# Filling in other work when banks are scarce, and one bank for the 128-key maxima of four heads

### Which function is being tuned?

```python
xn = _layernorm(x)                          # x: (4, 1024, 256), 16 heads of 16
q, k = rope(split_heads(xn @ Wq.T + bq)), rope(split_heads(xn @ Wk.T + bk))
v = split_heads(xn @ Wv.T + bv)
att = jnp.einsum('bhqd,bhkd->bhqk', q, k) / math.sqrt(16)
att = jnp.where(jnp.tril(ones(1024, 1024)), att, -jnp.inf)
y = jnp.einsum('bhqk,bhkd->bhqd', softmax(att), v)      # then merged: (4, 1024, 256)
prob = softmax(xn @ router_w.T + router_b); _, idx = top_k(prob, 4)   # 4 of 16 blocks of a token
h = relu(where(mask, xn @ w1.T + b1, 0))    # 1024 hidden columns, 64 in a block
out = x + (y @ Wo.T + bo) + (where(mask, h, 0) @ w2.T + b2)
```

### Which lines change?

Four things. The model's choice between pieces gets a new branch: when fewer than two banks are free by the model, a piece of other work goes before the next maximum or score, so long as no more than `SPARE` columns ahead of its share are done. The model's time from a batch's choice of blocks to its gates being loaded goes from 20,000 to 40,000 columns. The 128-key maxima of the four heads of a group are computed into one bank side by side, and VectorE reads them with one masked add and one reduction over four heads (and a small maximum with the first part in the second half) in place of four fused instructions. The look-ahead of the maxima is counted in heads.

```diff
--- before.py
+++ after.py
@@ -52,6 +52,9 @@
 MAXU = [(3, 0, 512), (2, 0, 384), (1, 0, 256), (0, 0, 128), (4, 0, 512), (5, 0, 512), (6, 0, 512), (7, 0, 512),
         (7, 1, 512), (6, 1, 384), (5, 1, 256), (4, 1, 128)]
 HALF_OF = [i // 4 for i, c, w in MAXU]
+
+
+SHARED_MAX = [GH if w == P else 1 for i, c, w in MAXU]
 
 BANKS, P_COLS, STACKS = 7, 2304, 3
 
@@ -221,7 +224,7 @@
 
 SPLIT, PLACE = 1200, 16000
 
-GATED, GATES = 500, 20000
+GATED, GATES = 500, 40000
 
 POOL = {"gate": 2700, "split": 3600, "sin": 5640, "cos": 5640, "add": 5640, "high": 2500, "rest": 5100, "mid": 2500,
         "low": 5100, "xn": 1580, "bias": 5700}
@@ -240,8 +243,8 @@
     order, bank, before = [], {}, {}
     clock, free, user, reader = 0, [0] * BANKS, [None] * BANKS, [None] * BANKS
     ready = {"scalar": 0, "vector": 0}
-    maxima = [("max", n, j) for n in range(GROUPS) for j in range(NU * GH)]
-    scored, maxed, summed, exps, begun = 0, 0, 0, {}, False
+    maxima = [("max", n, j) for n in range(GROUPS) for j in range(NU * GH) if j % SHARED_MAX[j // GH] == 0]
+    scored, maxed, heads, summed, exps, begun = 0, 0, 0, 0, {}, False
     placed, chores = {}, []
     to_turn = [(n, half) for n in range(GROUPS) for half in range(2)]
     gates = {}
@@ -289,14 +292,19 @@
         free[at] = ready[engine] + FREED
 
     def do_max():
-        nonlocal maxed, wide
+        nonlocal maxed, heads, wide
         what = maxima[maxed]
-        i, c, w = MAXU[what[2] // GH]
+        k = what[2] // GH
+        i, c, w = MAXU[k]
         order.append(what)
         wide = w > P
         maxed += 1
-        read(what, fill(what, w), 5 * w // 2 + (160 if i > 3 and c == 0 else 310))
-        n, k = (maxed - 1) // (NU * GH), (maxed - 1) % (NU * GH) + 1
+        heads += SHARED_MAX[k]
+        if SHARED_MAX[k] > 1:
+            read(what, fill(what, HALF), 3000 if c == 0 else 3300)
+        else:
+            read(what, fill(what, w), 5 * w // 2 + (160 if i > 3 and c == 0 else 310))
+        n, k = (heads - 1) // (NU * GH), (heads - 1) % (NU * GH) + 1
         if k in (4 * GH, NU * GH):
             pool_work(ready["vector"], ("split", n, 0 if k == 4 * GH else 1))
 
@@ -408,8 +416,11 @@
         do_work([("maxT",) + work])
         placed[work] = ready["vector"] + PLACE
 
+    def room():
+        return sum(at <= clock for at in free)
+
     def max_ready():
-        return maxed < len(maxima) and maxed < scored + AHEAD and may_fill("max")
+        return maxed < len(maxima) and heads < scored + AHEAD and may_fill("max")
 
     def wide_max_ready():
         return max_ready() and MAXU[maxima[maxed][2] // GH][2] > P
@@ -425,7 +436,7 @@
     begun = True
     pool_work(clock + 40000, *((step, 0, r) for r in (2, 3) for step in CHAIN[3:]))
     works = ffn(0, 0, 1) + hid(0, 1, *range(FB)) + ffn(0, 2, 3)
-    while maxed < 16 or not score_ready(0, 0):
+    while heads < 16 or not score_ready(0, 0):
         pump()
         if turn_ready():
             do_turn()
@@ -464,6 +475,8 @@
                 elif may_work and done + cost(works[0]) / 2 <= share - SPARE:
                     if not wide and wide_max_ready():
                         do_max()
+                    done += do_work(works)
+                elif may_work and room() < 2 and done < share + SPARE:
                     done += do_work(works)
                 elif max_ready():
                     do_max()
@@ -914,7 +927,7 @@
 
                 if n == 0 and half == 0:
                     pool.wait_ge(pad_set, 6)
-                pool.wait_ge(m_out, M_COUNT["max", n, (NU if half else 4) * GH - 1])
+                pool.wait_ge(m_out, M_COUNT["max", n, ((NU if half else 4) - 1) * GH])
                 if n:
                     pool.wait_ge(m_out, M_COUNT["maxT", n - 1, half])
                 top = row_max[:, n % 2, half].rearrange("p h i -> p (h i)")
@@ -1172,8 +1185,12 @@
                     pe.wait_ge(stacked[at], (n // STACKS + 1) * STACK_INC)
                 i, c, w = MAXU[k]
                 bank = free_bank("max", n, k * GH + h)
-                nc.tensor.matmul(bank[:, 0:w], q_st[0:KROWS, at, h, i * P:(i + 1) * P],
-                                 k_st[0:KROWS, at, h, c * HALF:c * HALF + w], start=True, stop=True).then_inc(m_fill, 1)
+                bank = bank[:, 0:SHARED_MAX[k] * w].rearrange("p (h w) -> p h w", w=w)
+                for d in range(SHARED_MAX[k]):
+                    last = nc.tensor.matmul(bank[:, d], q_st[0:KROWS, at, h + d, i * P:(i + 1) * P],
+                                            k_st[0:KROWS, at, h + d, c * HALF:c * HALF + w], start=(d == 0),
+                                            stop=(d == SHARED_MAX[k] - 1))
+                last.then_inc(m_fill, 1)
 
             def turn_maxima(n, half):
 
@@ -1445,8 +1462,18 @@
                 i, c, w = MAXU[k]
                 half, at = i // 4, i % 4
                 if c == 1:
-                    dve.wait_ge(m_out, M_COUNT["max", n, (4 + at) * GH + h])
+                    dve.wait_ge(m_out, M_COUNT["max", n, (4 + at) * GH + h + SHARED_MAX[k] - 1])
                 bank = filled("max", n, k * GH + h)
+                if SHARED_MAX[k] > 1:
+                    squares = bank.rearrange("p (h w) -> p h w", w=P)
+                    link(nc.vector.tensor_tensor(squares, squares, tri[:, None, HALF - P:].broadcast_to([P, GH, P]), ALU.add))
+                    to = row_max[:, n % 2, half, :, at]
+                    ins = nc.vector.tensor_reduce(to, squares, AX.X, ALU.max)
+                    if half:
+                        link(ins)
+                        ins = nc.vector.tensor_tensor(to, to, part_max[:, :, at], ALU.max)
+                    ins.then_inc(m_out, 1)
+                    return
                 to = row_max[:, n % 2, half, h, at:at + 1]
                 if half and c == 0:
                     ins = nc.vector.tensor_reduce(part_max[:, h, at:at + 1], bank[:, 0:w], AX.X, ALU.max)
```

### What does the profiler show before the change?

How to read it: one execution, slowest core, us unless ns; L and a number is a source line. 1 busy time by engine, 2 the same in 40 slices (tenths; PEclk the granted TensorE clock), 3 DMA queues, 4 the chain that set the end, 5 groups by cost and what they waited for, 6 DMA issues and landing times.

```text
span 808.9 us, 14257 instructions
## 1 busy us (share of the span) xinstructions
PE 793.1 (98%) x4987; PEld 470.3 (58%) x4987; DVE 596.6 (74%) x1817; ACT 410.8 (51%) x862; POOL 336.2 (42%) x347
## 2 busy tenths in 40 slices
PE   7999999999999999999999999999999999999998
PEld 3676454544456645656656655565666556465675
DVE  6869888698988757686796856769487777769313
ACT  4523545564655645555464554636365463556462
POOL 4494249346451175559142228728702013122120
PEclk9999999999999999999999999999999999999999
DMA  7962615232517362241343516143060544310021
GB/s 265 281 172 79 173 54 170 94 93 94 170 55 173 105 175 88 95 124 73 84 141 88 139 53 186 64 133 119 2 207 17 130 97 111 88 36 20 3 78 53
DMA packets 66358, 88.60 MB, mean 110 GB/s; under 512 B 7360, under 2 KB 34880, under 8 KB 66288
## 3 DMA queue, kind: packets, MB, share of 16 engines
q1 hardware_dynamic: 66288, 87.70, 37.2%
HBM read 49.71 MB, written 37.98 MB: 108 GB/s over the span
## 4 chain that ended last, share of the span: by engine, by line
PE 91%; ACT 5%; DVE 2%; issue 1%; DMA 1%; SPq 0%; ACTq 0%; DVEq 0%
PE o_bank L1254 16%; PE banks L1175 15%; PE banks L1147 14%; PE banks L1163 14%; PE banks L1236 14%; PE banks L1121 7%; ACT probs L1044 4%; PE banks L1130 4%; PE banks L1202 3%; PE banks L1240 2%; DVE banks L1455 1%; PE banks L1111 1%; DMA bqk_sb<-in_bk 1%; DVE part_max L1452 0%; PE banks L1152 0%
## 5 line engine op out<-in xcount | busy, mean ns | idle before, releaser
L1044 ACT ACTIVATE probs<-banks 128x512 f32<-128x512 f32 (+1 forms) x608 | 309.5, 583 | 268.5 <-PE banks L1240 142.9
L1236 PE MATMUL banks<-q_st,k_st 99*128 99x512 bf16 (+3 forms) x768 | 209.1, 327 | 4.9 <-ACT probs L1044 1.4
L1175 PE MATMUL banks<-k_st,q_st 96*128 96x512 bf16 (+3 forms) x768 | 210.9, 327 | 0.4 <-DVE row_max L1455 0.3
L1452 DVE TENSOR_REDUCE part_max<-banks 128x1 f32<-128x512 f32 x256 | 159.4, 677 | 8.8 <-PE banks L1175 8.5
L1455 DVE CUSTOM_DVE_ANT_0 banks<-banks,tri,part_max 128x512 f32<-128x512 f32 (+3 forms) x256 | 128.2, 554 | 49.3 <-PE banks L1175 49.2
L1455 DVE CUSTOM_DVE_ANT_0 banks<-banks,tri 128x512 f32<-128x512 f32 (+3 forms) x256 | 118.9, 515 | 29.5 <-PE banks L1175 29.0
L1147 PE MATMUL banks<-xnT,w_sb 128*128 128x256 f32 x512 | 134.0, 385 | 0.6 <-ACT probs L1044 0.3
L1254 PE MATMUL o_bank<-probs,v_sb 128*17 128x512 f32 (+3 forms) x1536 | 133.2, 487 | 0.1
L903 POOL TENSOR_TENSOR hT<-hT,gates 128x512 f32<-128x512 f32 x48 | 55.5, 1158 | 160.4 <-ACT hT L1030 139.9
L1163 PE MATMUL banks<-w_sb,hT 128*128 128x256 f32 x512 | 120.8, 381 | 0.0
L1175 PEld LDWEIGHTS banks<-k_st,q_st 96*128 96x128 bf16 x768 | 71.8, 97 | 75.2 <-issue 18.2
(11 more groups left out here) (103 smaller groups left out, 753.2 us busy)
## 6 DMA issues: line engine op xcount, KB each, us to landing
term_scratch<-pieces SPq DMA_DIRECT2D x84, 256.0 KB, 2.9
q_st<-term_scratch SPq DMA_DIRECT2D x16, 768.0 KB, 5.9
k_st<-term_scratch SPq DMA_DIRECT2D x16, 768.0 KB, 8.5
y_scratch<-o_norm SPq DMA_DIRECT2D x31, 256.0 KB, 2.4
gates<-gate_scratch SPq DMA_DIRECT2D x24, 256.0 KB, 6.3
acc<-in_x SPq DMA_DIRECT2D x8, 512.0 KB, 3.8
rope_sb<-y_scratch SPq DMA_DIRECT2D x15, 256.0 KB
out<-acc SPq DMA_DIRECT2D x7, 512.0 KB, 2.9
```

The lines of the kernel that those rows point to most:

```text
L1044: nc.scalar.activation(probs[:, h:h + shared(k), PROBS_AT[u]:PROBS_AT[u] + w], bank, ACT.Exp, scale=SCALE).then_inc(s_out, 1)
L1175: nc.tensor.matmul(bank[:, 0:w], q_st[0:KROWS, at, h, i * P:(i + 1) * P], k_st[0:KROWS, at, h, c * HALF:c * HALF + w], start=True, stop=Tr ...
L1236: last = nc.tensor.matmul(bank[:, i], k_st[0:SROWS, at, h + i, j * P:(j + 1) * P], q_st[0:SROWS, at, h + i, q0:q0 + w], start=(i == 0), st ...
L1452: ins = nc.vector.tensor_reduce(part_max[:, h, at:at + 1], bank[:, 0:w], AX.X, ALU.max)
```

### How fast was the old version?

| what | value |
|---|---|
| median of 3 runs | 811.6 us (811.57 to 813.07) |
| the profiled execution's own time | 810.76 us |
| its span | 808.9 us |
| TensorE (PE) busy | 793.1 us, 98% |
| VectorE (DVE) busy | 596.6 us, 74% |
| ScalarE (ACT) busy | 410.8 us, 51% |
| GpSimd (POOL) busy | 336.2 us, 42% |
| chain that ended last, by engine | PE 91%, ACT 5%, DVE 2%, issue 1%, DMA 1% |
| granted TensorE clock | 1.0 |

### Faster or slower?

Run time went down by 1.1%.

The kernel after takes 802.43 us (median of 4 runs, 801.42 to 802.99) beside 811.66 us for the kernel before on the same chip: ratio 0.9889, 95% interval 0.9876 to 0.9901, some 9.2 us less. The profiled execution took 802.99 us, its span is 801.0 us. Two executions had a mean granted clock of 0.998 (802.91 and 802.99 us) and two of 1.0 (801.42 and 801.96 us).

The account below looks back on a forecast made before the run. The prediction took TensorE, busy 98% of the span, as the bound and counted a bit over a third of 14 us of bank stops as won, about 5 us: 806.5 us, 8 times in 10 between 798.5 and 814.

Parts of the forecast that it names:

- only time in which TensorE starves for a bank can be won, and that the idle column hides most of it: Whole span: TensorE is busy 98%; only its starving for a bank can be won, more than the idle column shows.
- the stops are VectorE's, at the narrow maxima: After the 256-column maxima: a stop released by VectorE costs 0.43 us; one in each of 32 halves would be 14 us.
- sharing saves VectorE 0.4 us in each of 32 places: Four heads' 128-key maxima on VectorE: 1.82 us becomes 1.38 us, some 0.4 us in each of 32 places, about 13 us.
- the fill-in work goes into the stops: After the 256-column maxima: the scarce-bank rule puts projection or feed-forward blocks into the stops; no size of its own.
- the longer count for the gates moves little, as TensorE never waits at the feed-forward tiles: Feed-forward tiles: the longer landing time counted for the gates moves little, since TensorE shows no wait there; no size given.
- fill-in work spent early is missed later: Scores waiting for ScalarE's exponentials: one more 0.26 us stop in each of 32 halves, 8 us, about 820 us; slower 0.23.
- The size: Whole kernel: a bit over a third of the 14 us of stops is won, about 5 us.

### Why was the prediction right in direction and range, and short on the size?

The main cause: other work, filled in while fewer than two banks are free, takes the place of stops in which TensorE waits for ScalarE's exponentials. With this branch and the longer count for the gates alone, each maximum still in a bank of its own, these stops fell from 17.5 to 11.0 us and the kernel took 804.17 us beside 811.06, 6.9 of the change's 9.2 us; sharing the bank alone gave 2.65 us. With all of the change the stops are 7.7 us, and the span is 7.9 us shorter.

- *That only time in which TensorE starves for a bank can be won, and that the idle column hides most of it.* Held. The matmuls' own columns take some 738 us in both kernels. Measured from start to start, the stops between them are 47.0 us before and 39.0 us after, and the idle time that the profile shows hardly moved while busy time fell by 8.2 us.
- *That the stops are VectorE's, at the narrow maxima.* This step failed; it rested on a single stop of 0.43 us, multiplied by 32. Before the change 17.5 us of stops stood behind ScalarE's exponentials and 8.4 us behind VectorE; the change cut the first by 9.8 us and the second by 0.5 us.
- *That sharing saves VectorE 0.4 us in each of 32 places.* Wrong in sign. The sum took recorded lengths, 315 + 140 ns a head, as if they stood end to end; the fused operation and its accumulator read overlap, and the heads follow one another at 0.27 us. Four took 1.13 us by starts; in the shared form the third operation starts 1.46 us after the first and ends after 1.63 us, and VectorE is busy 7.0 us longer after the change. Sharing wins all the same, by 2.65 us alone, so not by VectorE's time. With the shared bank read by four fused operations as before the kernel took 800.62 us, where with a bank for each head it took 804.17 us; with the 256-key maxima of two heads in one bank as well it took 796.75 us. That speaks for fewer turns of a bank, but sharing also changes the order, and the two were not parted.
- *That the fill-in work goes into the stops.* Held, and it is the larger term, which the sum had left without a price of its own; but the stops that it took were ScalarE's and not VectorE's. It is not simply "more is better": filled in while fewer than three banks are free, the kernel took 806.05 us.
- *That the longer count for the gates moves little, as TensorE never waits at the feed-forward tiles.* Wrong. With the landing of the gates counted at 20,000 columns again, and the rest of the change kept, the kernel took 818.95 us, 16.5 us more. The new order lets the feed-forward blocks run earlier, and by the short count GpSimd's product with the gates then stands ahead of the split of the maxima; GpSimd waited 26.2 us for the gates to land, and TensorE 14.3 us for the split, then ran on at a granted clock of 0.50 for some 5 us. With the branch alone, on the short count, this happened at three batches: 843.55 us. The wait was looked for where the gated rows are read, and it comes where another result stands behind it in an engine's fixed order.
- *That fill-in work spent early is missed later.* As much as the exponentials show, it did not come: those stops fell. A new cost of another kind did: transposes of the next batch are now ahead of GpSimd's normalised rows, 3.3 us of stops, followed in the profiled run by a stretch at a mean granted clock of 0.58. Holding the transposes back gave nothing (804.21 us).
- *The size.* 5 us forecast, 9.2 us measured. The term that was too small is the branch's, 6.9 us with the gates counted long enough. That the sum came out on the right side was in part luck: it was a bit over a third of an estimated 14 us of stops behind VectorE, and those fell by 0.5 us.

Stops do not belong to one engine. With ScalarE's exponentials halved in the kernel before, its stops fell by 13.7 us, but VectorE's rose by 6.8 us; with the reduction of each shared bank done twice in the kernel after, 19.3 us more of VectorE's time, it took 14 to 17 us longer. What stays open is how much of the gain of any one order is chance; and differences of 1 to 2 us between runs can be the granted clock's, since one and the same program took 799.0 us at a mean of 1.0 and 803.91 us at 0.994.

### What carries over to other kernels?

Where one engine is busy 98% of the time and feeds two readers through a few buffers, measure its stops from start to start and by the reader that released them; work with another reader, put in when buffers are short, fills them. Price an operation by when the next one starts, not by its recorded length. When a schedule moves work earlier, the times that it assumes for slow arrivals become binding: one assumed landing that was too early cost 16.5 us, more than the whole change won.

### What did the runs show that was not expected?

- VectorE's fused mask-and-maximum over 128 columns with its accumulator read is recorded as 315 to 356 ns and 140 ns, yet the pairs follow one another at 0.27 us; the sum of recorded lengths in the 128-key maxima falls by 13 us while VectorE's busy time rises by 7.0 us.
- The gates landed long after the choice was copied out: the copy was at 243.20 us in the kernel after, and the first product with the gates at 266.96 us, 23.8 us later, after a wait for the gates; in the kernel before it was 14.9 us (244.85 to 259.70). The model's 40,000 columns are 16.7 us, its 20,000 were 8.3 us: the new count is still short, but enough for the order.
- Two stops of 1.4 and 1.6 us close together, with 0.8 us of matmul between them, were followed by the lower granted clock in the profiled run after: 0.58 over 112 to 116 us, and a projection's four passes lasted 3.32 us there, beside 1.98 us in a row of the kernel before.
